# A four-layer graph network on one core: block products as 64 by 64 quarters, and work moved between engines and turns

## What was changed

Products with two equal diagonal blocks (C in the first node stage; C, w31 and w32 in the last) are issued as two 64 by 64 quarters, with the zero blocks left out. In odd chunks (u odd) the quarters write the other half of the bank, so the result lies with exchanged halves; the number of such exchanges that a chunk goes through is even by the end. In the first node stage C and the column-half products go in pairs of chunks. In e1 and d1 the second relu moves from VectorE to ScalarE; in e7 a multiplication and a relu become one operation; in e8 the turns of TensorE and VectorE have another order, and the layer norm's last step lags one chunk more.

```diff
--- before.py
+++ after.py
@@ -317,7 +317,7 @@
         P_e6s = Phase(sems, BLOCKS, {"tr": 1, "sum": 1, "h": 1, "act": 1, "vec": 1, **LN}, {"ld": 2, "st": 1})
         NODE2 = {"h": 1, "act": 1, "vec": 1, **LN, "hid": 1, "relu0": 1, "g": 1, "sig": 1,
                  "add": 1, "row": 1, "sq2": 1, "var2": 1, "lnv2": 1, "rstd2": 1, "evrow": 1}
-        P_e7 = Phase(sems, BLOCKS, {"hid": 1, "evs": 1, "evd": 1, "msg": 1, "scan": 4, "vec": 3, "relu1": 1, "h": 1,
+        P_e7 = Phase(sems, BLOCKS, {"hid": 1, "evs": 1, "evd": 1, "msg": 1, "scan": 4, "vec": 2, "relu1": 1, "h": 1,
                                     "out": 1, "row": 1, "evrow": 1}, {"ld": 2, "lf": 2, "st": 3})
         P_node2a = Phase(sems, NODE2_FIRST, NODE2, {"ld": 1, "st": 2})
         P_e8 = Phase(sems, BLOCKS, {"tr": 1, "vec": 3, "g": 1, "msg": 1, "scan": 4, "sum": 2, "sig": 1,
@@ -342,7 +342,7 @@
         s_same, s_flags, s_head = sem("s_same"), sem("s_flags"), sem("s_head")
         s_ea_in, s_rank_copy, s_sorted, s_meta, s_pad, s_ea = (sem(n) for n in (
             "s_ea_in", "s_rank_copy", "s_sorted", "s_meta", "s_pad", "s_ea"))
-        s_passed_sp, s_passed_pool = sem("s_passed_sp"), sem("s_passed_pool")
+        s_passed_sp, s_passed_pool, s_passed_pe = sem("s_passed_sp"), sem("s_passed_pool"), sem("s_passed_pe")
 
 
         GATHERS = ["xs", "xd", "ov0", "ov1", "ov2", "ov3", "ov4"]
@@ -1061,11 +1061,19 @@
                     last = one(at_bank(P, u, h), M[name][rows, :], P.B[buf][rows, u, :])
                 return last
 
-            def back(P, u, k, wa, wb, a, b, more=False):
+            def back(P, u, k, wa, wb, a, b, more=False, turn=0):
 
                 for h, name, buf in ((0, wa, a), (1, wb, b)):
-                    rows = slice(64 * h, 64 * h + 64)
-                    last = mm(at_bank(P, u, k)[rows, :], M[name][:, rows], P.B[buf][:, u, :], start=not more, stop=True)
+                    rows, to = slice(64 * h, 64 * h + 64), slice(64 * (h ^ turn), 64 * (h ^ turn) + 64)
+                    last = mm(at_bank(P, u, k)[to, :], M[name][:, rows], P.B[buf][:, u, :], start=not more, stop=True)
+                return last
+
+            def quarters(P, u, k, w, value, stop=True):
+
+                pe.sem_inc(s_passed_pe, 1)
+                for h in (0, 1):
+                    rows, to = slice(64 * h, 64 * h + 64), slice(64 * (h ^ (u % 2)), 64 * (h ^ (u % 2)) + 64)
+                    last = mm(at_bank(P, u, k)[to, :], w[rows, rows], value[rows, :], start=True, stop=stop)
                 return last
 
 
@@ -1100,11 +1108,13 @@
 
                         P.free(pe, "out", i, u)
                         hidden(P, u, "in0").then_inc(P.s("hid"), 1)
-                    for u in us:
-                        P.wait(pe, "relu0", P.at(i, u))
-                        P.wait(pe, "relu1", P.at(i, u))
-                        mm(at_bank(P, u, 0), C[:, :], P.B["in0"][:, u, :], start=True, stop=False)
-                        back(P, u, 0, "w2ca", "w2cb", "a", "b", more=True).then_inc(P.s("y"), 1)
+                    for pair in (us[0:2], us[2:4]):
+                        for u in pair:
+                            P.wait(pe, "relu0", P.at(i, u))
+                            quarters(P, u, 0, C, P.B["in0"][:, u, :], stop=False)
+                        for u in pair:
+                            P.wait(pe, "relu1", P.at(i, u))
+                            back(P, u, 0, "w2ca", "w2cb", "a", "b", more=True, turn=u % 2).then_inc(P.s("y"), 1)
                     for u in us:
                         variance(P, i, u, 1)
                 in_groups(pe, P, body)
@@ -1357,16 +1367,16 @@
                 def body(i, us, more):
                     for u in us:
                         P.wait(pe, "vec", P.at(i, u))
-                        one(at_bank(P, u, 0), C[:, :], P.B["b"][:, u, :]).then_inc(P.s("y"), 1)
+                        quarters(P, u, 0, C, P.B["b"][:, u, :]).then_inc(P.s("y"), 1)
                     for u in us:
                         P.free(pe, "evrow", i, u)
                         variance(P, i, u, 1, buf="d")
                     for u in us:
                         P.wait(pe, "out", P.at(i, u))
-                        one(at_bank(P, u, 1), M["w31"], P.B["o0"][:, u, :]).then_inc(P.s("hid"), 1)
+                        quarters(P, u, 1, M["w31"], P.B["o0"][:, u, :]).then_inc(P.s("hid"), 1)
                     for u in us:
                         P.wait(pe, "relu0", P.at(i, u))
-                        one(at_bank(P, u, 0), M["w32"], P.B["a"][:, u, :]).then_inc(P.s("g"), 1)
+                        quarters(P, u, 0, M["w32"], P.B["a"][:, u, :]).then_inc(P.s("g"), 1)
                     if more:
                         for u in us:
                             P.wait(pe, "sig", P.at(i, u))
@@ -1402,7 +1412,7 @@
             def rows(i, u):
                 rows_of(P_e8, i, u, 1)
 
-            in_turn(pe, P_e8, [(1, g), (3, var), (4, rows), (2, y), (0, tr)])
+            in_turn(pe, P_e8, [(0, tr), (1, g), (3, var), (4, rows), (2, y)])
             P_e8.all_done(pe)
             node2(P_node2b)
 
@@ -1518,6 +1528,7 @@
                 P_e1.free(ac, "g", i, u)
                 P_e1.wait(ac, "hid", P_e1.at(i, u))
                 act(P_e1.B["c"][:, u, :], at_bank(P_e1, u, 0), ACT.Relu, bias=K["b1"]).then_inc(P_e1.s("relu0"), 1)
+                act(P_e1.B["d"][:, u, :], at_bank(P_e1, u, 1), ACT.Relu, bias=K["b1"]).then_inc(P_e1.s("relu1"), 1)
 
             def evrow(i, u):
                 rows_evac(P_e1, i, u, 1)
@@ -1529,6 +1540,8 @@
                 P_d1.free(ac, "var", i, u)
                 P_d1.wait(ac, "hid", P_d1.at(i, u))
                 act(P_d1.B["c"][:, u, :], at_bank(P_d1, u, 0), ACT.Relu, bias=K["b1"]).then_inc(P_d1.s("relu0"), 1)
+                P_d1.free(ac, "out", i, u)
+                act(P_d1.B["d"][:, u, :], at_bank(P_d1, u, 1), ACT.Relu, bias=K["b1"]).then_inc(P_d1.s("relu1"), 1)
 
             def sq(i, u):
                 square(P_d1, i, u, 1, K["cb2"])
@@ -2082,11 +2095,6 @@
                 own(P_e1, "vec", n, tt(P_e1.B["in0"][:, u, :], P_e1.B["in0"][:, u, :], at_bank(P_e1, u, 0), ALU.add), 2)
                 tt(P_e1.B["in0"][:, u, :], P_e1.B["in0"][:, u, :], P_e1.B["sdinv"][:, u, :], ALU.mult).then_inc(P_e1.s("vec"), 1)
 
-            def relu(i, u):
-                P_e1.free(dv, "g", i, u)
-                P_e1.wait(dv, "hid", P_e1.at(i, u))
-                relu_hidden(P_e1, i, u, 1, "d")
-
             def sums(i, u):
                 n = P_e1.at(i, u)
                 P_e1.stored(dv, "st", i, u)
@@ -2095,7 +2103,7 @@
                 own(P_e1, "msg", n, tt(P_e1.B["o1"][:, u, :], at_bank(P_e1, u, 0), P_e1.B["sdinv"][:, u, :], ALU.mult))
                 scan(P_e1, n, u, P_e1.B["e"], P_e1.B["o1"])
 
-            in_turn(dv, P_e1, [(2, sums), (1, relu), (0, source)])
+            in_turn(dv, P_e1, [(2, sums), (0, source)])
             P_e1.all_done(dv)
             clear_carry(2)
 
@@ -2107,11 +2115,6 @@
                 own(P_d1, "vec", n, tt(P_d1.B["f"][:, u, :], P_d1.B["o1"][:, u, :], P_d1.B["dinv"][:, u, :], ALU.mult), 1)
                 own(P_d1, "vec", n, tt(P_d1.B["f"][:, u, :], P_d1.B["f"][:, u, :], P_d1.B["in0"][:, u, :], ALU.add), 2)
                 tt(P_d1.B["f"][:, u, :], P_d1.B["f"][:, u, :], P_d1.B["dinv"][:, u, :], ALU.mult).then_inc(P_d1.s("vec"), 1)
-
-            def relu(i, u):
-                P_d1.free(dv, "out", i, u)
-                P_d1.wait(dv, "hid", P_d1.at(i, u))
-                relu_hidden(P_d1, i, u, 1, "d")
 
             def layer(i, u):
                 n = P_d1.at(i, u)
@@ -2126,7 +2129,7 @@
             def last(i, u):
                 normed(P_d1, i, u, 1, K["cb2"], rs="d")
 
-            in_turn(dv, P_d1, [(2, layer), (0, sums), (1, relu), (3, last)])
+            in_turn(dv, P_d1, [(2, layer), (0, sums), (3, last)])
             P_d1.all_done(dv)
 
             def source(i, u):
@@ -2387,8 +2390,7 @@
                 c, by = P_e7.B["c"][:, u, :], P_e7.B["dinv"][:, u, :]
                 own(P_e7, "vec", n, tt(c, c, by, ALU.mult), 1)
                 own(P_e7, "vec", n, tt(c, c, P_e7.B["e"][:, u, :], ALU.add), 2)
-                own(P_e7, "vec", n, tt(c, c, by, ALU.mult), 3)
-                v.tensor_scalar(c, c, 0.0, None, ALU.max).then_inc(P_e7.s("relu1"), 1)
+                v.scalar_tensor_tensor(out=c, in0=c, scalar=0.0, in1=by, op0=ALU.max, op1=ALU.mult).then_inc(P_e7.s("relu1"), 1)
 
             def times(i, u):
                 n = P_e7.at(i, u)
@@ -2458,7 +2460,7 @@
                 P_e8.free(dv, "row", i, u)
                 normed(P_e8, i, u, 1, None, stored=False, rs="b")
 
-            in_turn(dv, P_e8, [(3, last), (1, sums), (0, source)])
+            in_turn(dv, P_e8, [(0, source), (4, last), (1, sums)])
             P_e8.all_done(dv)
             node2(P_node2b)
```

## The computation

```python
def gcn_conv(x, W, b, src, dst, n):        # layer 0: twice, 64 -> 128 -> 64, relu between
    h = x @ W
    s, d = concat([src, loop]), concat([dst, loop])
    deg = segment_sum(ones, d); dinv = rsqrt(deg)
    out = segment_sum(h[s] * (dinv[s] * dinv[d])[:, None], d)
    return out + b
...
x = _layernorm(x + L0(x, edge_index, W1, b1, W2, b2))
x = _layernorm(x + L1(x, edge_attr, src, dst, ...))   # gated messages, batch norms, softplus
x = _layernorm(x + L2(x, edge_index, W, b, ...))      # (x + agg) @ W, batch norm over nodes, relu
x = _layernorm(x + L3(x, edge_index, edge_weight, W1, b1, W2, b2))  # two weighted convolutions, relu, sigmoid
```

## Baseline

| what | value |
| --- | --- |
| profiled execution, its own time | 3909.41 us |
| its span | 3907.8 us |
| busy: TensorE, VectorE, ScalarE, GpSimd | 71%, 61%, 54%, 59% |
| chain that ended last, by engine | PE 41%, DVE 22%, ACT 12%, issue 12%, POOL 5%, DMA 4% |
| HBM traffic over the span | 180 GB/s |

### Its profile

The page is one execution under the profiler, slowest core; times in us unless marked ns, Lnnn a source line. Parts: engine busy times, 40 slices in busy tenths (PEclk is TensorE's granted clock), DMA queues, the critical chain, the costliest instruction groups (busy, mean ns, idle before and its releaser), DMA issues.

```text
span 3907.8 us, 48773 instructions
## 1 busy us (share of the span) xinstructions
PE 2756.7 (71%) x7642; PEld 1173.0 (30%) x7642; DVE 2381.3 (61%) x4067; ACT 2113.1 (54%) x3413; POOL 2287.1 (59%) x1910
## 2 busy tenths in 40 slices
PE   2964899988656698125788766656667999455795
PEld 1423222222221244111233332222223455222342
DVE  2987333322878687776455596443596777555474
ACT  0222466655113344878788766445425888344584
POOL 6787777778838884018884004787004888287046
PEclk9985899999879899557899877768888999677897
DMA  5339655545867797445555474476694443687242
GB/s 137 95 93 278 194 162 167 156 137 172 263 217 206 202 298 230 154 158 173 160 173 168 151 247 130 105 234 187 203 275 143 126 113 112 186 204 200 85 116 75
DMA packets 418917, 672.64 MB, mean 172 GB/s; under 512 B 111401, under 2 KB 336410, under 8 KB 418688
## 3 DMA queue, kind: packets, MB, share of 16 engines
q1 hardware_dynamic: 327360, 591.46, 49.4%
q0 software_dynamic: 91456, 80.17, 9.1%
HBM read 404.51 MB, written 296.98 MB: 180 GB/s over the span
## 4 chain that ended last, share of the span: by engine, by line
PE 41%; DVE 22%; ACT 12%; issue 12%; POOL 5%; DMA 4%; DVEq 1%; SPq 1%; ACTq 0%; POOLq 0%
PE banks L1055 30%; DVE bufs L2044 8%; ACT bufs L1423 5%; PE banks L1068 4%; POOL gat L938 4%; DVE bufs L2029 4%; PE banks L1051 3%; PE banks L1106 3%; ACT bufs L1425 2%; DVE bufs L2032 2%; DVE bufs L1944 1%; ACT bufs L1616 1%; DMA tab<-rows_out 1%; DVEq L40 1%; DVE bufs L2284 1%
## 5 line engine op out<-in xcount | busy, mean ns | idle before, releaser
L938 POOL DMA_INDIRECT gat<-tab,gidx x1000 | 1336.2, 1336 | 350.2 <-issue 305.2
L1055 PE MATMUL banks<-bufs,mats 128*128 128x500 f32 (+1 forms) x1850 | 839.7, 672 | 323.4 <-DVE bufs L2445 145.0
L2044 DVE TENSOR_TENSOR bufs<-bufs 128x500 f32<-128x500 f32 x800 | 537.1, 679 | 159.4 <-ACT bufs L1706 52.8
L938 POOL DMA_INDIRECT gat<-in_x,gidx x400 | 525.6, 1314 | 140.7 <-issue 129.2
L1055 PE MATMUL banks<-bufs,C 128*128 128x500 f32 x750 | 423.0, 695 | 241.2 <-DVE bufs L2044 147.5
L1055 PE MATMUL banks<-bufs,J 128*128 128x500 f32 x1050 | 530.7, 632 | 30.1 <-ACT bufs L1417 30.0
L1055 PEld LDWEIGHTS banks<-bufs,mats 128*128 128x128 f32 (+1 forms) x1850 | 270.0, 204 | 816.0 <-issue 366.7
L1423 ACT ACTIVATE bufs<-banks,cols 128x500 f32<-128x500 f32 x525 | 350.7, 668 | 285.1 <-PE banks L1055 284.9
L929 POOL COPY gidx<-src_info 125x16 int32 (+2 forms) x65 | 16.5, 254 | 791.7 <-DMA tab<-rows_out 788.4
L1015 POOL DMA_INDIRECT out<-gat,gidx x200 | 251.8, 1259 | 226.4 <-issue 211.6
L1944 DVE SCALAR_TENSOR_TENSOR bufs<-banks,cols,bufs 128x500 f32<-128x500 f32 x225 | 165.4, 735 | 341.0 <-ACT bufs L1425 340.9
(11 more groups left out here) (235 smaller groups left out, 3842.8 us busy)
## 6 DMA issues: line engine op xcount, KB each, us to landing
x<-bufs SPq DMA_DIRECT2D x200, 250.0 KB
bufs<-x SPq DMA_DIRECT2D x200, 250.0 KB
tab<-rows_out SPq DMA_DIRECT2D x125, 256.0 KB
rows_in<-ov SPq DMA_DIRECT2D x125, 256.0 KB
ov<-gat POOLq DMA_DIRECT2D x60, 512.0 KB
bufs<-rows SPq DMA_DIRECT2D x200, 125.0 KB
bufs<-in_xt SPq DMA_DIRECT2D x100, 250.0 KB
out<-rows_out SPq DMA_DIRECT2D x100, 224.0 KB
```

The source lines that it names most:

```text
L938: po.indirect_dma_start(dst[0:TILE, u, at, :], None, source, bass.IndirectOffsetOnAxis(ap=gidx[:, u, t:t + 1], axis=0), bounds_check=bound ...
L1055: return mm(dst, w, v, start=True, stop=True)
L2044: return v.tensor_tensor(out, a, b, op)
```

## Forecast, written ahead of the run

TensorE was taken to pace the node stages, the order of turns the last edge stage, a gather to cap early gains. Savings of 30 + 12 + 9 + 17 + 65 = 133 us gave 3776 us, range 3725 to 3835.

## On the chip

Change in run time: +2.4%.

The changed kernel takes 4000.29 us (median of four runs, 3995.91 to 4004.28) beside 3909.24 us: 1.0235 times the time before, 95% interval 1.0217 to 1.0252. The profiled execution has a span of 3994.3 us beside 3907.8 us, 86.5 us more.

The account below looks back on a forecast made before the run.

Parts of the forecast that it names:

- Putting the source first breaks the loop of roots and sources: Last edge stage: VectorE waits 109.3 us for roots, TensorE 129.0 us for source; source first ends this, 65 us less.
- the forecast's 10 us a turn: Last edge stage: a chunk's 12.6 us falls to 10, from VectorE's work of 7.1 us and DMA at 0.79.
- Its reading that no engine is busy 34 of 60 us in this stage: Last edge stage: no engine is busy 34 of 60 us, so the order of the turns decides.
- The first node stage gains 50 us: First node stage: C side by side for two chunks costs about half, 2 us a group of four, 50 us in all.
- the first gather of table rows lets only 30 of some 65 us through: Third edge stage: the gather ends about 1085 us, the stage not before about 1110, so 30 us reach the end.
- The stage after e1, d1, passes on 12 of its 18 us: Stage after the third edge stage: VectorE loses 0.73 us a chunk, 18 us, of which 12 are counted.
- e7 loses one VectorE operation, 9 us: Stage with relu1: a VectorE operation of 0.42 us goes, saving 9 us.
- The last node stage gains only 0.7 us a group of four: Last node stage: three of five large products halve, but ScalarE and its variance-to-sigmoid wait leave 17 us over 25 groups.
- The other side: Quartered stages: TensorE, idler, gets 1.2 GHz, a last-node group takes about 30 us, ending near 3980 us; slower had 0.05.

Follow-up runs that it names:

- e8: Not a run but a stage of the kernel: the last edge stage, 329.1 us before the change and 460.9 us after.
- e2: Not a run but a stage of the kernel, beginning at 1336.6 us before the change and 1287.2 us after; its gather ends at 1514.2 and 1502.7 us.

## Looking back

### Why the prediction was wrong

The forecast was 3776 us, 133 us less; the kernel took 4000.29 us, 91 us more. The main cause is VectorE's order in one stage: in the last edge stage (e8) VectorE's turn now begins with the source of the newest chunk, the operations that take in the chunk's loaded rows, and the layer norm's last step of the chunk four back stands behind it. SyncE issues the newest chunk's loads behind the store of an old chunk, and that store waits for an evacuation, which waits for the layer norm's last step. So every load is issued only after the source of the turn before, and its landing lies open in every turn: VectorE waits 174.1 us for loaded rows in 14 turns, a turn takes about 20 us instead of 12.6, and the stage 460.9 us instead of 329.1. With this stage's two orders (TensorE's and VectorE's) put back alone, the kernel took 3868.84 us; with the new orders kept and the loads issued ahead of the store, 3808.9 us; with only the lag of the layer norm's last step put back from four chunks to three, 3872.39 us. So the loss needs the longer lag and the loads behind the store together with the new order; VectorE's order was not put back by itself. TensorE's new order alone does not cause it, since it stands in the last two of these kernels.

Point by point:

- *Putting the source first breaks the loop of roots and sources and saves 65 us in the last edge stage.* This is the step that failed, and by its premise. VectorE's wait for the roots and TensorE's for the source did go: with the loads ahead of the store the stage takes 262.6 us, 68 us less than the 330.7 us of the old orders, close to the 65 us forecast. That does not bear out the forecast's 10 us a turn: it was taken from VectorE's work and a DMA share of 0.79, while the share is 0.98 in that kernel, and what sets its turn is not shown. The forecast looked at the engines' queues and at the share of DMA, not at when a load is issued, and the last step's longer lag stood in its sum at nothing. It took the loads to be there whenever a turn began, because the profile of before names no wait for a load in this stage; their landing was hidden only because source came last, some 13 us after their issue. The sign of the whole forecast hung on that. Its reading that no engine is busy 34 of 60 us in this stage also passes over GpSimd, at 49.19; but the waits name no engine that waits for GpSimd there.
- *The first node stage gains 50 us, but the first gather of table rows lets only 30 of some 65 us through, the part of the third edge stage (e1) included.* The first node stage gained 62 us (417.1 to 354.8 us from its first product to the next stage's first), and a pair's quarters took 1.00 us where C alone had taken about 1.0 us a chunk. The Trainium skill, in "TensorEngine Tiling (Array Packing)", section "Tiling Modes", says that different tiles can load weights and multiply in parallel; the trace agrees, with 16 quarter passes in 1.91 us where 8 whole ones had taken 3.52 us. The cap was there too, and lower: e1 was done 15.0 us earlier, not 30. The mis-sized term is the end of e1: it came 32.7 us behind the gather's end where 25 us had been taken, and the gather itself ended 5.3 us later than before (0.1 to 5.1 us later in the other kernels with the quarters). With the last edge stage's old orders, the kernel took 3868.84 us with the first stage's quarters and 3866.13 us without them: no gain of theirs is seen at the end. Without them e1 was still done 19.1 us earlier than before, so most of what did pass came from the relu moved to ScalarE.
- *The stage after e1, d1, passes on 12 of its 18 us.* It gained 33.8 us, from 188.8 to 155.0 us between the starts of its first product and of e2's, and passed on none. e2 needs the rows of the second gather, which started 15.0 us earlier and ended 11.5 us earlier, and the third gather started 11.4 us earlier. The forecast had the cap by a gather once and did not ask for it again one stage on. Of the 42 us counted for these two terms, 11.4 us came (12.2 to 18.9 us in the other kernels).
- *e7 loses one VectorE operation, 9 us.* The stretch from the fourth to the fifth gather became 14.0 us shorter (587.5 to 573.5 us); right in kind. In the runs that left e7 as changed and altered other stages the same stretch was 577.2 to 582.8 us, 4.7 to 10.3 us shorter than before, so 9 us lies within the spread.
- *The last node stage gains only 0.7 us a group of four, since ScalarE and the chain from variance to sigmoid bind it.* Right in size: a group went from 21.43 to 20.71 us, and the two parts gained 11.7 and 7.4 us where 17 us had been forecast for both. That ScalarE and its chain bind the stage was not tested: TensorE's busy time fell from 59.10 to 55.59 us of 60, and ScalarE's stands at 53.16. The Trainium skill, in "TensorEngine Tiling (Array Packing)", section "Performance Considerations", warns that tiling speeds up TensorE but not the evacuation of PSUM, which may become the bottleneck after a fourfold gain. The trace points the same way at a gain under twofold: 36.2 of ScalarE's 53.16 us are steps that read banks.
- *The other side: TensorE, idler, is granted 1.2 GHz in the quartered stages.* This did not happen: the granted clock stayed at 1.00 within both quartered stages (0.94 to 0.96 in the stretches at their edges). That the 3980 us of this way lie near the measured 4000.29 us is chance. The clock was lower in the last edge stage (0.62 after, 0.76 before), where TensorE was busy 26.32 us of 60 instead of 30.65. It does not hold the loop up by itself: with the same instructions in the same order and the loads ahead of the store, TensorE was busy 36.99 us at a clock of 0.83.

### What to carry to other kernels

Before a step is moved to the front of an engine's turn, follow what it reads back to the queue that issues the load, and ask what that queue waits for ahead of it: a load issued behind a store is tied to the whole path that fills the store, and a turn that needs the load first turns this into a loop. That a profile names no wait for a load says only that the landing is hidden now, not that there is room; read how long before its use it was issued. And where stages are fed by a gather that runs at its own pace, time saved ahead of it is counted only up to the gather's end, at every gather anew.

### What the runs showed of the hardware

An indirect gather of 125 rows by GpSimd is not of fixed length. When the change let e1's transfers run beside the gather (DMA share 0.84 instead of 0.63 between 900 and 1000 us), the mean gather between 860 and 1000 us took 1413 ns instead of 1297 ns. The other runs go the same way: 1357 to 1420 ns in the three with the first stage's quarters (DMA share 0.82 or 0.83), 1306 ns in the one without (0.64). That the transfers cause it is read from this agreement alone. Over the whole pass little is left of it: 363.0 us instead of 355.2, but 358.3 and 358.7 us in two kernels that differ only in the first stage's quarters. This is the gather's line in that window in the kernel before (groups by line, busy us, mean ns | idle before):

```profile
L938 POOL DMA_INDIRECT gat<-tab,gidx x80 | 103.7, 1297 | 27.9 <-issue 24.9 <-POOL gat L932 3.0
```

And after the change:

```profile
L938 POOL DMA_INDIRECT gat<-tab,gidx x75 | 106.0, 1413 | 26.4 <-issue 23.1 <-POOL gat L932 3.0 <-DMA ov<-gat 0.3
```

And two quarters from different row halves seem to write the two halves of one PSUM bank at the same time, beside two more in another bank. In the last node stage four chunks' products with C took 3.52 us as 8 whole passes of 500 columns, and take 1.91 us as 16 quarter passes (timelines before and after the change):

```profile
3303.70 3.52 PE L1055 MATMUL banks<-bufs,C 128*128 128x500 f32 x8
```

```profile
3100.68 1.91 PE L1076 MATMUL banks<-bufs,C 64*64 64x500 f32 x16
```

A whole pass follows the last after about 0.44 us. If a quarter pass needs as long, sixteen in turn would take some 7 us, so between three and four ran at once (an estimate from these two lines). A chunk's two quarters write the same bank, so with four at once both halves of a bank are being written. No run here takes the quarters apart.
